# The last tile group of two gather passes: rows fetched by SyncE instead of GpSimd

**Profiler page.** The page is one execution under the profiler, slowest core; times in us unless marked ns, Lnnn a source line. Parts: engine busy times, 40 slices in busy tenths (PEclk is TensorE's granted clock), DMA queues, the critical chain, the costliest instruction groups (busy, mean ns, idle before and its releaser), DMA issues.

```text
span 3483.6 us, 62756 instructions
## 1 busy us (share of the span) xinstructions
PE 2172.9 (62%) x16498; PEld 1931.4 (55%) x16525; DVE 2417.9 (69%) x7688; ACT 1274.8 (37%) x3441; POOL 2002.7 (57%) x2076
## 2 busy tenths in 40 slices
PE   5991240566665557776566676636555554899898
PEld 4981230455554345555456565535454453799797
DVE  8997961777776569999836656575787887544544
ACT  4220020222332123333357777744777774100000
POOL 2777777777776477777357777725777772000000
PEclk9995555666666665555665655666777777999899
DMA  3210001111213123333333333324444442122222
GB/s 89 68 56 4 4 22 29 48 53 53 52 53 49 52 71 93 92 93 91 51 94 79 79 80 81 72 18 147 132 128 131 131 122 43 56 82 67 60 82 68
DMA packets 171647, 250.33 MB, mean 72 GB/s; under 512 B 52006, under 2 KB 120412, under 8 KB 171154
## 3 DMA queue, kind: packets, MB, share of 16 engines
q0 software_dynamic: 72704, 138.94, 16.9%
q1 hardware_dynamic: 94276, 96.20, 9.3%
q10 hardware_dynamic: 4430, 12.43, 1.0%
HBM read 217.00 MB, written 30.41 MB: 71 GB/s over the span
## 4 chain that ended last, share of the span: by engine, by line
POOL 46%; PE 19%; issue 18%; DVE 12%; DMA 2%; DVEq 1%; ACT 1%; POOLq 0%; ACTq 0%; SPq 0%
POOL arena L725 19%; POOL pool L725 16%; POOL rec_dram L702 8%; PE psum L1526 6%; PE psum L1521 6%; DVE arena L2094 3%; POOL ACC L725 2%; PE psum L1240 2%; DVE ACC L2366 2%; PE psum L1278 1%; DMA arena<-tab_dram,tblk 1%; DVE pool L2354 1%; PE psum L1115 1%; PE psum L1268 1%; DVE pool L1751 1%
## 5 line engine op out<-in xcount | busy, mean ns | idle before, releaser
L725 POOL DMA_INDIRECT arena<-tab_dram,tblk x832 | 795.0, 955 | 408.2 <-issue 249.6
L702 POOL DMA_INDIRECT rec_dram<-arena,ACC x400 | 396.0, 990 | 185.7 <-issue 118.9
L725 POOL DMA_INDIRECT pool<-tab_dram,arena x416 | 401.1, 964 | 131.4 <-issue 126.5
L1577 PE MATMUL psum<-pool 128*128 128x136 f32 (+1 forms) x1664 | 365.4, 402 | 82.6 <-DVE pool L2290 76.4
L1577 PEld LDWEIGHTS psum<-pool 128*128 128x128 f32 x1664 | 339.2, 293 | 94.2 <-issue 54.6
L1391 PE MATMUL psum<-pool 128*128 128x128 f32 x832 | 193.0, 426 | 292.7 <-DMA pool<-tab_dram,arena 208.6
L2094 DVE TENSOR_SCALAR arena<-fwd,arena 128x128 bf16<-128x128 bf16 x2112 | 359.2, 289 | 1.0 <-PE psum L1433 1.0
L2146 DVE CAST pool<-pool 128x1024 bf16<-128x1024 uint8 (+1 forms) x264 | 182.3, 694 | 241.7 <-PE psum L1521 133.4
L1391 PEld LDWEIGHTS psum<-pool 128*128 128x128 f32 x832 | 179.9, 328 | 297.1 <-DVE pool L2159 129.8
L725 POOL DMA_INDIRECT pool<-tab_dram,tblk x272 | 263.8, 970 | 125.6 <-issue 80.5
L867 ACT ACTIVATE arena<-psum,key 128x128 bf16<-128x128 f32 x416 | 146.0, 377 | 473.0 <-PE psum L1334 465.7
(11 more groups left out here) (375 smaller groups left out, 4907.1 us busy)
## 6 DMA issues: line engine op xcount, KB each, us to landing
pool<-items_dram SPq DMA_DIRECT2D x264, 128.0 KB, 2.1
pool<-dst_dram SPq DMA_DIRECT2D x104, 256.0 KB, 3.5
items_dram<-pool SPq DMA_DIRECT2D x132, 128.0 KB, 2.0
arena<-tab_dram,tblk POOLq DMA_INDIRECT x832
HN<-in_edge_attr_dram ACTq DMA_DIRECT2D x23, 500.0 KB
pool<-tab_dram,arena POOLq DMA_INDIRECT x416
rec_dram<-arena,ACC POOLq DMA_INDIRECT x400, 2.1
pool<-tab_dram,tblk POOLq DMA_INDIRECT x272
```

The costliest lines, as they stand in the source:

```text
L702: nc.gpsimd.indirect_dma_start(rec_dram, bass.IndirectOffsetOnAxis(ap=row_all[:, c:c + 1], axis=0), rec_all[:, c, :], None).then_inc(s_sca ...
L725: nc.gpsimd.indirect_dma_start(to[:, j, :], None, tab_dram[k], bass.IndirectOffsetOnAxis(ap=idx[:, G * g + j:G * g + j + 1], axis=0)).then ...
L1577: last_ = nc.tensor.matmul(bank[j // 3][:, (j % 3) * ww:(j % 3 + 1) * ww], OHF[:, half, j, :], weighed[k][:, half, j, :], start=True, stop ...
```

**Timings so far.**

| what | before |
|---|---|
| median of 3 runs | 3489.11 us (3486.65 to 3492.18) |
| time of the profiled execution | 3485.43 us |
| its span | 3483.6 us |
| busy: PE, DVE, ACT, POOL | 62%, 69%, 37%, 57% |
| mean granted TensorE clock | 0.709 |
| gathers of pass 0 (416) | first start 597.0 us, last start 1123.7 us |
| gathers of the walks (832) | first start 1766.4 us, last start 2897.2 us |
| PE waiting for gathered rows at L1391 (pass 0) | 208.6 us, 29 times |
| DVE waiting for gathered rows at L2223 (first walk) | 175.4 us, 49 times |
| SyncE's longest wait at L619 (covers pass 0) | 562.5 us |

**Reference program.**

```python
# layer 0, twice (the first of the two is "the first pass")
val = edge_weight * rsqrt(d[col]) * rsqrt(d[row])
z = segment_sum(val[:, None] * h[row], col) @ conv_w[i] + conv_b[i]
# layer 1 ("the first walk"): 4 heads, weights from a softmax over the edges of a node
att = leaky(a . [h[src], h[tgt], e]);  m = max(segment_max(att, tgt), 0)
ex = exp(att - m[tgt]);  w = ex / denom[tgt]
h_prime = segment_sum(w[:, :, None] * h[src], tgt)
# layer 2: the same kind of sum with 8 heads (q . k);  layer 3: two gated sums
```

**Change tried.** In pass 0 the 8 tiles of the last group, and in the first walk 6 of the 8, are no longer fetched by indirect DMAs of GpSimd. SyncE writes the last group's row numbers to DRAM, reads them back into one partition, loads them into registers (32 values at once, for four lanes) and issues one DMA of a single row for each lane and tile: 1024 in pass 0, 768 in the first walk. The rows go to a place of their own. In pass 0 SyncE does this in one stretch, before it waits for the next table; in the walk it does three lanes after each `dstb` load from group 3 on. The consumers of the last group read the new place and wait for it. TensorE's loop of pass 0 has its last round peeled.

```diff
--- before.py
+++ after.py
@@ -1,5 +1,6 @@
 import concourse.bass as bass
 from concourse import mybir
+import itertools
 from contextlib import ExitStack
 
 F32 = mybir.dt.float32
@@ -62,6 +63,15 @@
 WW = {2: D + 8, 3: D + 2 * H + 1}
 
 
+SINGLE = {0: 8, 1: 0, 2: 6, 3: 0}
+AT_ONCE = 4
+
+
+def singles_until(k):
+
+    return 16 * P * sum(SINGLE[q] for q in range(k + 1))
+
+
 def groups_before(k, kinds):
 
     return sum(GROUPS for q in PASSES[:k] if q in kinds)
@@ -69,7 +79,8 @@
 
 def deep_rows(k, g):
 
-    return 16 * G * (sum((GROUPS - 1 - g % DEEP) // DEEP + 1 for q in range(1, k)) + 1)
+    fewer = 16 * sum(SINGLE[q] for q in range(1, k)) if g % DEEP == (GROUPS - 1) % DEEP else 0
+    return 16 * G * (sum((GROUPS - 1 - g % DEEP) // DEEP + 1 for q in range(1, k)) + 1) - fewer
 
 
 def bite_loads(m):
@@ -179,6 +190,7 @@
         items_dram = nc.dram_tensor("items_dram", (P, ITEMS * P), U8).ap()
         tile_dram = nc.dram_tensor("tile_dram", (1, FIRSTS), F32).ap()
         behind_dram = nc.dram_tensor("behind_dram", (1, FIRSTS), BF16).ap()
+        index_dram = [nc.dram_tensor(f"index{k}_dram", (G * P,), I32).ap() for k in range(3)]
         where_dram = nc.dram_tensor("where_dram", (1, 2 * TILES), I32).ap()
 
 
@@ -379,6 +391,9 @@
             (step, count) = halves.ap[-1]
             return bass.AP(halves.tensor, halves.offset + 1, [*halves.ap[:-1], [2 * step, count // 2]])
         newblk = sb("newblk", [P, 2, SLOTS * H + 1])
+        index_row = sb("index_row", [1, 2 * P], I32)
+        own_home = {0: FT[:, 0:G * D].rearrange("p (t f) -> p t f", t=G),
+                 2: MT[:, 0:G * WIDTH[2]].rearrange("p (t f) -> p t f", t=G)}
 
         psum = ctx.enter_context(nc.psum_tensor("psum", [P, 4096], F32))
         bank = [psum[:, 512 * i:512 * (i + 1)] for i in range(8)]
@@ -524,6 +539,8 @@
         s_dve = sem("s_dve")
         s_act = sem("s_act")
         s_out = sem("s_out")
+        s_index = sem("s_index")
+        s_single = sem("s_single")
 
         block = ctx.enter_context(nc.Block())
 
@@ -619,6 +636,41 @@
                     sp.dma_start(to[c * 4 * P:(c + 1) * 4 * P, :].rearrange("(b p) f -> p b f", p=P), of[:, 4 * c:4 * c + 4, :]).then_inc(landed, 16)
                 else:
                     sp.dma_start(to[c * 4 * P:N, :], of[0:TAIL, 4 * c, :]).then_inc(landed, 16)
+
+            index_loads = [0]
+
+            def index_landed(ins):
+
+                ins.then_inc(s_index, 16)
+                index_loads[0] += 16
+                sp.wait_ge(s_index, index_loads[0])
+
+            def single_rows(k):
+
+                first = G - SINGLE[k]
+                idx = idx_u if k == 0 else idx_s
+                sp.wait_ge(s_idx, 2 if k == 0 else 3)
+                index_landed(sp.dma_start(index_dram[k].rearrange("(p t) -> p t", t=G),
+                                          idx[:, TILES - G:TILES].bitcast(I32)))
+                sp.wait_ge(s_stored[k], 16 * CHUNKS)
+                for lane_ in range(P):
+                    at = lane_ % 32 * G
+                    if lane_ % 16 == 0:
+                        index_landed(sp.dma_start(index_row[0:1, at:at + 16 * G],
+                                                  index_dram[k][G * lane_:G * (lane_ + 16)].rearrange("(o p) -> o p", o=1)))
+                    if lane_ % AT_ONCE == 0:
+                        _, rows_ = nc.values_load_multi_w_load_instructions(
+                            index_row[0:1, at:at + AT_ONCE * G], engines=[sp.engine], min_val=0, max_val=N - 1,
+                            skip_runtime_bounds_check_because="the table holds node numbers")
+                    for t in range(first, G):
+                        sp.dma_start(own_home[k][lane_:lane_ + 1, t, :],
+                                     tab_dram[k][bass.ds(rows_[lane_ % AT_ONCE * G + t], 1), :]).then_inc(s_single, 16)
+                    yield
+
+            def some(batches, count):
+
+                for _ in itertools.islice(batches, count):
+                    pass
 
             assert T_CH[-1] == (CHUNKS - 1, 1)
             sp.wait_ge(s_itemv, 2)
@@ -637,6 +689,7 @@
                 sp.wait_ge(s_scat[r], 16 * G * ((COLS // G - 1 - r) // 3 + 1))
             sp.dma_start(recU[:, 0:EARLY, :].rearrange("p t r -> p (t r)"), rec_rows[:, 0:EARLY * REC]).then_inc(s_recf, 16)
             sp.dma_start(recU[:, EARLY:TILES, :].rearrange("p t r -> p (t r)"), rec_rows[:, EARLY * REC:TILES * REC]).then_inc(s_recl, 16)
+            some(single_rows(0), P)
             for k in range(1, 4):
                 for c, n in T_CH:
                     if k == 3:
@@ -657,11 +710,14 @@
                         sp.dma_start(items_dram[:, PACK * P * b:PACK * P * (b + 1)], packed[b % PACKS_A_GROUP]).then_inc(s_kept_items[b % PACKS_A_GROUP], 16)
                 if k in HEADS:
                     n0 = groups_before(k, ("part",))
+                    singles = single_rows(k) if SINGLE[k] else iter(())
                     for g in range(GROUPS):
                         if n0 or g >= 4:
                             sp.wait_ge(s_sq, n0 + g - 3)
                         sp.dma_start(dstb[:, g % 4, :, :].rearrange("p t n -> p (t n)"),
                                      dst_dram[g:g + 1, :].broadcast_to([P, G * P])).then_inc(s_dstb[g % 4], 16)
+                        if g >= 3:
+                            some(singles, 3)
             for b in range(PACKS_A_GROUP):
                 sp.wait_ge(s_kept_items[b], 16 * ((PACKS - 1 - b) // PACKS_A_GROUP + 1))
             sp.wait_ge(s_turned, CHUNKS * TURNED[5] + 1)
@@ -721,7 +777,9 @@
                         to, landed = rows[:, g % RING], s_rows[g % RING]
                         if g >= RING:
                             pool.wait_ge(s_part, g - RING + 1)
-                    for j in range(G):
+                    if g == GROUPS - 1 and SINGLE[k]:
+                        to = own_home[k]
+                    for j in range(G if g < GROUPS - 1 else G - SINGLE[k]):
                         nc.gpsimd.indirect_dma_start(
                             to[:, j, :], None, tab_dram[k],
                             bass.IndirectOffsetOnAxis(ap=idx[:, G * g + j:G * g + j + 1], axis=0)).then_inc(landed, 16)
@@ -1380,16 +1438,22 @@
             def sum_pass(k):
                 if k in IN_PSUM:
                     return long_pass(k)
-                for i in steps(pe, ITERS):
+                for i in rounds(pe, ITERS):
                     for q in range(RING):
                         g = RING * i + q
+                        of = rows[:, q]
                         pe.wait_ge(s_ohw, G * (g + 1))
                         if there(g - 2):
                             pe.wait_ge(s_acc, g - 1)
-                        pe.wait_ge(s_rows[q], 16 * G * (i + 1))
+                        if isinstance(g, int) and g == GROUPS - 1:
+                            of = own_home[k]
+                            pe.wait_ge(s_rows[q], 16 * (G * (i + 1) - SINGLE[k]))
+                            pe.wait_ge(s_single, singles_until(k))
+                        else:
+                            pe.wait_ge(s_rows[q], 16 * G * (i + 1))
                         for j in range(G):
                             last = nc.tensor.matmul(bank[4 + 2 * (q % 2) + j // 4][:, (j % 4) * P:(j % 4 + 1) * P],
-                                                    rows[:, q, j, :], OH[:, q, j, :], start=True, stop=True)
+                                                    of[:, j, :], OH[:, q, j, :], start=True, stop=True)
                         last.then_inc(s_part, 1)
                         sort_keys(g, q % 2)
                         if there(g - 1):
@@ -2211,14 +2275,24 @@
                     dve.wait_ge(s_got, n0 + g + 1)
                     if half == 0 and (p0 or there(p - 2)):
                         dve.wait_ge(s_sub, p0 + p - 1)
-                    dve.wait_ge(s_slot[slot], deep_rows(k, slot) + 16 * G * i)
-
-                def key_of(u, half):
-                    return wide[k][:, 2 * u + half, :, D:D + 4] if k == 2 else wide[k][:, 2 * u + half, :, 0:D]
+                    if isinstance(p, int) and g == GROUPS - 1 and SINGLE[k]:
+                        dve.wait_ge(s_slot[slot], deep_rows(k, slot) + 16 * G * i - 16 * SINGLE[k])
+                        dve.wait_ge(s_single, singles_until(k))
+                    else:
+                        dve.wait_ge(s_slot[slot], deep_rows(k, slot) + 16 * G * i)
+
+                def home_of(p, slot, half):
+
+                    if isinstance(p, int) and 2 * p + half == GROUPS - 1 and SINGLE[k]:
+                        return own_home[k]
+                    return wide[k][:, slot]
+
+                def key_of(p, u, half):
+                    return home_of(p, 2 * u + half, half)[:, :, D:D + 4] if k == 2 else home_of(p, 2 * u + half, half)[:, :, 0:D]
 
                 def score_first(p, u, half):
 
-                    r = key_of(u, half)
+                    r = key_of(p, u, half)
                     if k == 2:
```

(2 more changed lines are left out.)

**After the run.** New time over old: 0.9978, so close to no change.

| what | before | after |
|---|---|---|
| median | 3488.06 us (18 runs, 3484.41 to 3493.74) | 3481.22 us (18 runs, 3475.42 to 3483.64) |
| ratio, with its 95% interval | | 0.9978 (0.997 to 0.9985) |
| time of the profiled execution | 3485.43 us | 3480.64 us |
| its span | 3483.6 us | 3478.8 us |
| mean granted TensorE clock | 0.709 | 0.714 |

The kernel is 6.84 us faster by the medians; the ratio's interval leaves 5.2 to 10.5 us. The two profiled executions differ by 4.8 us only, but the stages in which the change acts can be followed to a few tenths of a microsecond in them.

The account below looks back on a forecast made before the run. The prediction took GpSimd's gathers to set the first pass's pace, with only the last group's wait removed: 3489.1 - 6.9 = 3482.2 us, put at 3482.5 us, between 3474 and 3502.

Parts of the forecast that it names:

- The step that took the gain as less than the gathers' own time: End of first pass: gathers end about 10.1 us earlier, but only the last group stops waiting, so the gain is 6.9 us.
- TensorE's time for a group: First pass: one group with its sort work occupies TensorE for 5.9 us, so group 51 could begin near 1125.6 us.
- TensorE waits for rows in nearly every group: First pass: GpSimd's gathers, one every 1.27 us, set the pace and keep TensorE waiting in nearly every group.
- SyncE was fast enough: First pass: SyncE's 1024 rows, started near 601 us, are done between 1040 and 1100 us, before group 51 near 1125.6 us.
- The term that was too small: SyncE's row fetches: 0.32 us an issue and 0.06 us for the address, within 0.40 to 0.46 us a row.
- The load of 32 register values: SyncE's row fetches: loading 32 row numbers into registers takes 0.6 to 2.4 us; eight values had taken 0.60 us.
- The walk gave nothing: First walk: no gain expected, as group 50's gather comes no sooner and VectorE has no idle time before group 51.
- SyncE's share of a group: First walk: 18 rows a group need about 8.3 us of GpSimd's 10.1 us, so destination loads should stay ahead.
- The forecast's way to a slower kernel: Register-addressed DMAs cost 0.6 us, not 0.43; SyncE's 10.8 us paces walk groups: about 3635 us; chance of slower 0.20.

**Why the prediction was right.**

The change made the kernel 6.84 us faster (ratio 0.9978, 0.997 to 0.9985), where 3482.5 us and a gain of 6.6 us had been forecast.

**The main cause: the last group of the first pass no longer waits for gathers.** TensorE began the last group 13.14 us after the one before it, waiting for GpSimd's eight gathers; now it begins 5.92 us after it, with no wait. That is 7.22 us, and the whole first pass is 7.3 us shorter (from its first gather to the first of the second pass, 570.7 us before and 563.4 us after). The medians' 6.84 us agree within their interval of 5.2 to 10.5 us. With the first pass's part of the change alone the ratio was 0.9981 (0.9972 to 0.999), with the walk's part alone 1.0002 (0.9993 to 1.0011).

**The step that took the gain as less than the gathers' own time was right, and its size was read 0.3 us too small.** The forecast took away eight gathers of 1.25 us each, 10 us, but the rows of the group before come no sooner, and it put TensorE's time for a group at 5.9 us; so only the wait before the last group goes. It put that at 6.9 us, from a start of group 50 at 1119.70 us. That row of the trace lacks the first of the 16 matmuls: group 50 began at 1119.36 us. The same sum with this start gives 7.2 us, and 7.22 us were measured. The 5.9 us were read from group 48. In the kernel before, group 49 occupied TensorE for 6.49 us and group 50 for 6.25 us, so it was partly luck that group 50 took just 5.92 us in the changed kernel. The forecast also said that TensorE waits for rows in nearly every group; it was 29 of 52 groups.

**What the forecast had not seen: the last gathers were slow.** It took the distance between the last two groups as it stood in the trace and didn't ask why it was more than the 10.0 us a group that GpSimd's pace gives; it was 13.14 us, and group 50 came 12.99 us after group 49. The last 13 of the 416 tiles hold no edges and each of their gathers read table row 0 in all 128 lanes: five tiles of group 50 and all of group 51. From 1115 us the DMA engines were 0.91 to 0.98 busy at 39 to 41 GB/s, beside 0.19 to 0.23 at 52 to 54 GB/s before 1110 us. With different rows named in these tiles the share stayed at 0.17 to 0.18 to the last gather and the last two groups were 9.99 us apart. So about 3.2 us (13.14 less 9.99) of the 7.2 us are not GpSimd's issue time but slow transfers that the change takes away with the gathers: with only four tiles moved, 6.5 us were gained, which is more than their 5.0 us of issue time. An expectation for those four tiles by issue times alone (5.0 us) missed by this. With different rows named in the padding, the change still shortens the last distance, from 9.99 to 4.67 us.

**SyncE was fast enough, with less to spare than forecast.** The forecast had 0.40 to 0.46 us a row beside some 27 us for the transfers of the row numbers, and an end between 1040 and 1100 us; with all of these it took 0.492 us a row and ended at 1108.5 us, outside that range and 16 us before it was needed. The term that was too small is the row itself: 0.405 us in a burst, where an issue of 0.32 us and 0.06 us for the address had been allowed. The load of 32 register values took 2.117 us, inside the 0.6 to 2.4 us that had been allowed. The Trainium skill's page "DMA: Bandwidth & Descriptors", section "Latency and other measured facts", gives a floor of about 600 ns for such a load; 8 values took 0.598 us on VectorE's queue here, in agreement. Set beside it, the 32 values on SyncE's queue come to 0.063 us for each further value ((2.117 - 0.598) / 24), an estimate from two different queues.

**The walk gave nothing, as forecast, and its margin was thinner.** VectorE reaches the walk's last group after work on older pairs and has no wait before it, in both traces. From the walk's first gather to that point it took 535.0 us before and 534.6 us after. SyncE's share of a group was forecast at 8.3 us and took 9.8 us, against the 10.1 us at which groups arrive: until its last row was issued it never waited for a place in the ring of destinations. The forecast's way to a slower kernel, SyncE's share pacing the groups, does exist: with all eight tiles of the walk given to SyncE, its work a group was 12.3 us, ScalarE waited 157.2 us for destination loads, the walk was 62 us longer than in the changed kernel, and the kernel took 3547.58 us in its one execution, beside 3494.87 us of the kernel before on that chip.

**Open:** the two profiled executions of the whole program differ by 4.8 us, though the trace of the changed kernel is 8.3 to 8.7 us ahead from the end of the first pass to the last gather; the end of the program, where nothing was changed, took 3.8 us longer in it (590.2 against 586.4 us after the last gather's start). The granted clock in the stretch from 3200 to 3300 us was 0.81 there and 0.88 before; why, no run isolates. In the two kernels whose padding named different rows, a gather of GpSimd took 952 ns in the median in place of 944, and the kernel before with that edit was no faster as a whole (ratio 1.0005, 0.9995 to 1.0014), though its slow gathers were gone; why GpSimd was slower there is open too. The medians of 18 runs each are the measure.

**What to carry to other kernels.**

When work is taken from the end of a pass, the gain is bounded by how fast the consumer could follow on, not by the time of the work taken: read the distance of the last two consumers and the consumer's own time for one. See that the row of a trace which a sum starts from is whole: a view that begins in the middle of a batch shows a later start. Compare the last distance with those in the middle of the pass; if it is longer, ask what differs. Here it was tiles of padding that all named one row. Look also at what the work is for: the group that the change fetches by another way held no edges of this graph. An idle queue can take over such work, at 0.49 us a row of 512 bytes here, but its sum over a group has to stay under the pace of the group.

**What the runs showed of the hardware.**

- Gathers of 128 rows of 512 bytes that all name row 0 kept the DMA engines busy at 0.91 to 0.98 and took about 1.63 us each, against a share of 0.17 to 0.23 and a pace of 1.25 to 1.27 us set by GpSimd for different rows. The same rise stands at the end of other passes of the kernel before (0.99 in the first walk from 2285 us, 0.90 in the second pass from 1690 us) and is gone with different rows (0.19 and 0.30 there).
- SyncE fetched single rows whose address came from a register at 0.225 us an issue, plus 0.037 us and 0.029 us of register operations; in a burst of 18 the pace was 0.405 us (7.28 us). With different rows named it was no different (7.56 us for a burst of 18 in the same place of the walk, and 7.56 us with row 0). The Trainium skill's page "GPSIMD Engine Reference", section "Key points", calls GpSimd the only option for gathers by index; a row at a time, with the index in a register, SyncE does one too, as the trace shows with 1792 rows.
- A batch of 16 matmuls took 3.75 us for group 50 and 2.03 us for group 51 in the changed kernel. The first ran after 7.12 us of idle time, with a granted clock of 0.50 from 1118 to 1122 us (the lower of the two levels, 1.2 GHz); the second followed other work without a gap, and the stretch from 1124 to 1126.1 us has 1.00 (2.4 GHz).
